# Router logits with 49-pixel blocks of activations as stationary operands, and gates transposed in quarters of the array

### What is the reference?

```python
x = conv2d(fake_quant(x), fake_quant(weight)) + bias          # (32, 64, 56, 56), scales over all images
t = transpose(group_norm(x, gn_scale, gn_bias)).reshape(-1, 64)
probs = softmax(t @ Wg)                                        # 8 experts
topw, topi = top_k(probs, 2);  topw /= topw.sum(-1)
gates = zeros((T, 8)).at[arange(T)[:, None], topi].set(topw)
g = einsum('tc,eci->tei', t, w1) + b1;  u = einsum('tc,eci->tei', t, w3) + b3
ye = einsum('tei,eic->tec', silu(g) * u, w2) + b2
routed = einsum('tec,te->tc', ye, gates)
shared = (silu(t @ sw1 + sb1) * (t @ sw3 + sb3)) @ sw2 + sb2
out = x + routed + shared
```

### What was edited?

The logits are now made in one stage: blocks of 49 pixels are the stationary operand (64 channels by 49 pixels), and the router's 8 columns move. That is 64 matmuls per image, in the four quarters of the array in turn, written to both banks of the step's up slot. `route`, its copy-out and the folding matrix go. The logits stand on 49 rows of each 64, so VectorE's operations keep their 256 elements on 113 partitions. `gate_rows` takes 8 matmuls of 49 columns in two quarters in place of 4 of 98 columns. In the steps of `logits` the first half of the up products waits until the logits are copied out, and image 0's stage waits for three of the four copy-outs of image 1's convolution. Image 0's router runs at steps 0 to 9 in place of 0 to 10.

```diff
-RB = 98
+RB = 49
-TB = TN // RB
+TB = TN // 2 // RB
-ROUTE_AT = [0, 22, of(1, 10), of(2, 10)]
-LOGITS_AT = [2, 24, of(1, 12), of(2, 12)]
+LOGITS_AT = [0, 22, of(1, 10), of(2, 10)]
-TANH_AT = [5, ...; GATES_AT = [7, ...; VALUES_AT = [7, ...; ROWS_AT = [10, ...
+TANH_AT = [4, ...; GATES_AT = [6, ...; VALUES_AT = [6, ...; ROWS_AT = [9, ...
...
             def aux_free(n, what):
                 pe.wait_ge(aux_read, aux_use(n, what))
+                if AUX_AT[n, what] == 0:
+                    pe.wait_ge(conv_read, TILES + 3)
                 if AUX_AT[n, what] > 0:
                     pe.wait_ge(s_done, AUX_AT[n, what])
...
-            def route(n):
-                ...
-                for i in range(2):
-                    for a in range(2):
-                        for j in range(2):
-                            t, to = 2 * i + j, (2 * a + j) * 4 * E
-                            ins = pe.matmul(aux(n, "route")[to:to + 4 * E, 0:TN], wg_sb[a * C:(a + 1) * C, i, :],
-                                            tok[n % 2][a * C:(a + 1) * C, t * TN:(t + 1) * TN],
-                                            start=(i == 0), stop=(i == 1))
             def logits(n):
                 aux_free(n, "logits")
-                pe.wait_ge(aux_read, aux_use(n, "route") + 1)
-                for b in range(TB):
-                    ins = pe.matmul(aux(n, "logits")[0:RB, b * GRP * E:(b + 1) * GRP * E],
-                                    lgT[:, b * RB:(b + 1) * RB], fold_sb[:], start=True, stop=True)
+                for t in range(TILES):
+                    for b in range(TB):
+                        for m in range(2):
+                            for a in range(2):
+                                rows, at = slice(a * C, (a + 1) * C), t * TN + m * TN // 2 + b * RB
+                                ins = pe.matmul(
+                                    u_slot(AUX_AT[n, "logits"])[m * C:m * C + RB, a, (b * TILES + t) * E:(b * TILES + t + 1) * E],
+                                    tok[n % 2][rows, at:at + RB], gstage[rows, :], start=True, stop=True)
...
             def gate_rows(n):
                 for b in range(TB):
-                    ins = pe.matmul(aux(n, "gates")[0:GRP * E, b * RB:(b + 1) * RB],
-                                    gt[:, b * GRP:(b + 1) * GRP, :].rearrange("p g e -> p (g e)"), ident_sb[:],
-                                    start=True, stop=True)
+                    for m in range(2):
+                        rows = slice(m * C, m * C + RB)
+                        ins = pe.matmul(aux(n, "gates")[m * C:(m + 1) * C, b * RB:(b + 1) * RB],
+                                        gt[rows, b * GRP:(b + 1) * GRP, :].rearrange("p g e -> p (g e)"),
+                                        ident_sb[rows, :], start=True, stop=True)
...
             def up_and_second_half(kk):
                 if kk:
                     pe.wait_ge(s_done, kk)
+                if kk in LOGITS_AT:
+                    pe.wait_ge(aux_read, aux_up_to(kk))
                 up(u_slot(kk), kk, UP, 0).then_inc(u_done, 1)
```

More of the change, by code:

```diff
@@ L23 @@
 WP = W + 2
-RB = 98
-BLK = POS // RB
-TB = TN // RB
+RB = 49
+TB = TN // 2 // RB
+RP_ROWS = C + RB
 GRP = 2 * TILES
+BLOCKS = GRP * TB
 STEPS = TILES * NE
@@ L64 @@
 XN_AT = [(), (17, 19), of(1, 4, 6), of(2, 4, 6)]
-ROUTE_AT = [0, 22, of(1, 10), of(2, 10)]
-LOGITS_AT = [2, 24, of(1, 12), of(2, 12)]
-TOP_AT = [(1, 1, 2, 2, 3, 3, 4, 4, 5, 5, 6, 6), (23, 24, 25) + 9 * (26,),
+LOGITS_AT = [0, 22, of(1, 10), of(2, 10)]
+TOP_AT = [(0, 0, 1, 1, 2, 2, 3, 3, 4, 4, 5, 5), (23, 24, 25) + 9 * (26,),
           of(1, 12, 12, 14, 14, 16, 16, 18, 18, 20, 20, 22, 22), of(2, 12, 12, 14, 14, 16, 16, 18, 18, 20, 20, 22, 22)]
[L69 to L72, removed]
+TANH_AT = [4, -1, of(1, 19), of(2, 19)]
+GATES_AT = [6, 26, of(1, 24), of(2, 24)]
+VALUES_AT = [6, 27, of(1, 23), of(2, 23)]
+ROWS_AT = [9, 30, of(1, 28), of(2, 28)]
 QUANT_AT = [(), (), (10, 11), of(1, 6, 8)]
@@ L88 @@
 HIGH, LOW = 0, 1
-PACK = [9 * C, E, 1, 1, 1, 2 * NE, NE, P, RB, GRP * E, E]
+PACK = [9 * C, E, 1, 1, 1, 2 * NE, NE, P, RB, E]
 PACKED = sum(PACK)
@@ L104 @@
 for _n in range(N_IMG):
-    AUX_AT |= {(_n, "mean"): MEAN_AT[_n], (_n, "var"): VAR_AT[_n], (_n, "route"): ROUTE_AT[_n],
+    AUX_AT |= {(_n, "mean"): MEAN_AT[_n], (_n, "var"): VAR_AT[_n],
                (_n, "logits"): LOGITS_AT[_n], (_n, "gates"): ROWS_AT[_n]}
@@ L111, in aux_use, with aux_made @@
     return AUX_ORDER.index((n, what))
+def aux_made(n, what):
+    return sum(1 + (w in ("logits", "gates")) for _, w in AUX_ORDER[:aux_use(n, what) + 1])
 def aux_up_to(kk):
@@ L225, in conv_moe @@
         group_sb = part()
-        ident_sb = part(RB)
-        fold_sb = part()
-        rev_sb = part(RB)
+        ident_sb = part()
+        rev_sb = part(RP_ROWS)
         wq = sb("wq", [P, 3, 3, C])
@@ L233, in conv_moe @@
         w2_sb = sb("w2_sb", [P, NE, C])
-        wg_sb = sb("wg_sb", [P, 2, 4 * E])
         half_sb = sb("half_sb", [P, P])
@@ L273, in conv_moe @@
         tok = [sb(f"tok_{i}", [P, POS]) for i in range(2)]
[L275 to L290, removed]
+        lg = sb("lg", [RP_ROWS, BLOCKS, E])
+        m1 = sb("m1", [RP_ROWS, BLOCKS])
+        m2 = sb("m2", [RP_ROWS, BLOCKS])
+        eq = sb("eq", [RP_ROWS, BLOCKS, E])
+        mx = sb("mx", [RP_ROWS, BLOCKS])
+        oh1 = sb("oh1", [RP_ROWS, BLOCKS, E])
+        oh2 = sb("oh2", [RP_ROWS, BLOCKS, E])
+        lg2 = sb("lg2", [RP_ROWS, BLOCKS, E])
+        dl = sb("dl", [RP_ROWS, BLOCKS])
+        ew = sb("ew", [RP_ROWS, BLOCKS])
+        p1 = sb("p1", [RP_ROWS, BLOCKS])
+        p2 = sb("p2", [RP_ROWS, BLOCKS])
+        gt = sb("gt", [RP_ROWS, BLOCKS, E])
+        gr = sb("gr", [RP_ROWS, BLOCKS, E])
+        gT = sb("gT", [P, TN // 2])
         s_sb = [sb(f"s_{i}", [P, 2, TN]) for i in range(2)]
@@ L340, in conv_moe @@
         conv_w = sem("conv_w")
-        wg_done = sem("wg_done")
         x_used = sem("x_used")
@@ L379, in conv_moe @@
         WE_DMAS = 16 * 2
-        N_CONST = 11
-        WG_PARTS = 2
+        N_CONST = 10
         def wait_bank(engine, kk):
@@ L399, in over_e @@
         def over_e(a):
-            return a[:].unsqueeze(2).broadcast_to([RB, 2 * BLK, E])
-        rev_b = rev_sb[:].unsqueeze(1).broadcast_to([RB, 2 * BLK, E])
+            return a[:].unsqueeze(2).broadcast_to([RP_ROWS, BLOCKS, E])
+        rev_b = rev_sb[:].unsqueeze(1).broadcast_to([RP_ROWS, BLOCKS, E])
         def after(engine, n, j):
@@ L472, in store_gates @@
                 sp.wait_ge(aux_read, aux_use(n, "gates") + 1)
-                sp.dma_start(gates_d[par].rearrange("g e n -> (g e) n"), gT[:]).then_inc(gates_out, 16)
+                for m in range(2):
+                    sp.dma_start(gates_d[par].rearrange("g e (m n) -> m (g e) n", m=2)[m], gT[m * C:(m + 1) * C]
+                                 ).then_inc(gates_out, 16)
             def load_gates(n, par, t):
@@ L479, in load_gates @@
                     sp.dma_start(gb[t % 2][a * C:(a + 1) * C],
-                                 gates_d[par, 2 * t + a].unsqueeze(0).broadcast_to([C, E, TN])
+                                 gates_d[par, TILES * a + t].unsqueeze(0).broadcast_to([C, E, TN])
                                  ).then_inc(gb_in[t % 2], 16)
@@ L502, in body @@
                     store_gates(0, 0)
-                    sp.wait_ge(gates_out, 16)
+                    sp.wait_ge(gates_out, 32)
                     load_gates(0, 0, 0)
@@ L520, in body @@
                     store_gates(p + 1, 1 - par)
-                    sp.wait_ge(gates_out, 16 * (p + 2))
+                    sp.wait_ge(gates_out, 32 * (p + 2))
                     load_gates(p + 1, 1 - par, 0)
@@ L541, in _ @@
             pool.memset(cw[:].bitcast(F32), 0.0).then_inc(consts, 1)
-            pool.memset(wg_sb[:], 0.0).then_inc(consts, 1)
             pool.memset(magic_sb[:], -MAGIC).then_inc(consts, 1)
@@ L547, in _ @@
             pool.wait_ge(consts, N_CONST)
-            for i in range(WG_PARTS):
-                pool.tensor_copy(wg_sb[:, i, i * E:(i + 1) * E], gstage[:]).then_inc(wg_done, 1)
             pool.wait_ge(scale_w, 1)
@@ L636, in aux_copy @@
             def aux_copy(n, what, dst, src):
-                act.wait_ge(aux_done, aux_use(n, what) + 1)
+                act.wait_ge(aux_done, aux_made(n, what))
                 act.activation(dst, src, ACT.Copy).then_inc(aux_read, 1)
             def group_mean(n):
-                act.wait_ge(aux_done, aux_use(n, "mean") + 1)
+                act.wait_ge(aux_done, aux_made(n, "mean"))
                 act.activation(ngmean[:], aux(n, "mean")[:, 0:1], ACT.Copy, scale=-1.0).then_inc(aux_read, 1)
@@ L650, in group_var @@
             def group_var(n):
-                act.wait_ge(aux_done, aux_use(n, "var") + 1)
+                act.wait_ge(aux_done, aux_made(n, "var"))
                 act.activation(gvar[:], aux(n, "var")[:, 0:1], ACT.Identity, bias=eps_sb[:, 0:1]).then_inc(aux_read, 1)
-            def logits_t(n):
```

(58 more changed lines are left out.)

### Where does the old version spend its time?

One profiled execution on the slowest core, in us unless ns is written; L12 is line 12 of the kernel. 1 busy time (PEld: TensorE's weight loads), 2 busy tenths in 40 slices (PEclk: granted clock), 3 DMA queues, 4 the chain that ended last, 5 costly groups with the idle time before them and its releaser, 6 DMA issues.

```text
span 448.3 us, 11424 instructions; the slowest of 8 cores (443.5 to 448.3 us)
## 1 busy us (share of the span) xinstructions
PE 354.3 (79%) x3848; PEld 198.0 (44%) x3848; DVE 313.7 (70%) x398; ACT 207.2 (46%) x295; POOL 193.9 (43%) x210
## 2 busy tenths in 40 slices
PE   0000000899999999999999999998999999999995
PEld 0000000798554448444445754444445444555452
DVE  1677776861786658678779558684797778677767
ACT  1000000065568853676765455663565554555551
POOL 6000420000011674888746436623566672466652
PEclk9999999999999999999999999999999999999998
DMA  7999999831006674156646420651064256233700
GB/s 208 321 334 344 327 336 322 271 83 68 1 11 146 143 200 110 37 128 152 147 110 163 107 57 20 146 138 35 1 164 113 51 135 157 46 90 76 163 21 19
DMA packets 11479, 61.67 MB, mean 138 GB/s; under 512 B 1568, under 2 KB 4128, under 8 KB 9248
## 3 DMA queue, kind: packets, MB, share of 16 engines
q1 hardware_dynamic: 10992, 59.01, 48.8%
q10 hardware_dynamic: 432, 1.94, 1.5%
HBM read 54.93 MB, written 3.61 MB: 131 GB/s over the span
## 4 chain that ended last, share of the span: by engine, by line
PE 71%; DMA 14%; DVE 7%; issue 6%; ACT 1%; SPq 1%; POOL 0%; DVEq 0%; ACTq 0%; POOLq 0%
PE slot L1261 40%; PE ye L1269 19%; DMA amring<-in_x 14%; PE slot L1111 8%; DVE amall L820 2%; PE slot L1178 1%; PE slot L1189 1%; DVE h L1019 1%; PE slot L1199 1%; DVE amall L851 1%; DVE prod L1043 0%; SPq L435 0%; ACT s L755 0%; DVE prod L1060 0%; DVE acc L1054 0%
## 5 line engine op out<-in xcount | busy, mean ns | idle before, releaser
L1261 PE MATMUL slot<-tok,mstage 64*64 64x392 f32 x2304 | 287.8, 492 | 3.1 <-issue 2.3
L1269 PE MATMUL ye<-h,w_sb 64*64 64x392 f32 x1136 | 205.4, 489 | 1.8 <-issue 1.6
L1019 DVE SCALAR_TENSOR_TENSOR h<-slot,packed,s 128x784 f32<-128x784 f32 x144 | 148.7, 1033 | 56.0 <-PE slot L1261 45.9
L755 ACT ACTIVATE s<-slot,packed 128x784 f32<-128x784 f32 x144 | 131.7, 915 | 105.2 <-PE slot L1261 103.5
L1261 PEld LDWEIGHTS slot<-tok,mstage 64*64 64x64 f32 x2304 | 128.2, 132 | 93.0 <-issue 72.9
L1269 PEld LDWEIGHTS ye<-h,w_sb 64*64 64x64 f32 x1136 | 80.3, 133 | 50.5 <-issue 41.3
L590 POOL TENSOR_TENSOR pprod<-yes,amring 128x392 f32<-128x392 f32 x62 | 63.9, 1030 | 51.6 <-ACT yes L765 51.2
L608 POOL TENSOR_TENSOR acc<-acc,pprod 128x392 f32<-128x392 f32 x62 | 63.9, 1031 | 12.7 <-POOL pprod L590 11.2
L820 DVE TENSOR_REDUCE amall<-amring 128x1 f32<-128x1568 f32 x28 | 50.0, 1785 | 18.2 <-DMA amring<-in_x 18.2
L608 POOL TENSOR_TENSOR acc<-acc,prod 128x392 f32<-128x392 f32 x39 | 40.1, 1028 | 48.1 <-DVE prod L1060 32.1
L1043 DVE SCALAR_TENSOR_TENSOR prod<-ye,packed,amring 128x392 f32<-128x392 f32 x49 | 30.6, 625 | 31.9 <-PE ye L1269 31.7
(11 more groups left out here) (112 smaller groups left out, 202.6 us busy)
## 6 DMA issues: line engine op xcount, KB each, us to landing
amring<-gates_d SPq DMA_DIRECT2D x32, 784.0 KB, 9.1
amring<-in_x SPq DMA_DIRECT2D x29, 784.0 KB, 7.8
out<-acc SPq DMA_DIRECT2D x16, 196.0 KB, 9.4
xin<-in_x SPq DMA_DIRECT2D x3, 784.0 KB, 8.0
q_oth<-q_own SPq DMA_DIRECT2D x6, 391.5 KB, 5.6
amring<-in_x SPq DMA_DIRECT2D x3, 392.0 KB, 6.6
mstage<-in_w ACTq DMA_DIRECT2D x1, 1152.0 KB, 7.7
packed<-in_consts ACTq DMA_DIRECT2D x1, 456.0 KB, 8.4
```

Source lines behind the costliest of these rows:

```text
L755: act.activation(s_sb[kk % 2][:], g_slot(kk)[:, :, 0:TN], ACT.Silu, bias=b13_sb[:, expert_of(k), 0:1]).then_inc(s_done, 1)
L1019: dve.scalar_tensor_tensor(h_sb[kk % H_RING][:], u_slot(kk)[:, :, 0:TN], b13_sb[:, expert_of(k), 1:2], s_sb[kk % 2][:], ALU.add, ALU.mult) ...
L1261: ins = pe.matmul(out[half, a, 0:TN], mstage[rows, expert_of(k), w, half], tok[p % 2][rows, t * TN:(t + 1) * TN], start=True, stop=True)
L1269: ins = pe.matmul(down_bank(kk)[a * C:(a + 1) * C, 0:TN], w2_sb[rows, expert_of(kk % STEPS), :], h_sb[kk % H_RING][rows, a, :], start=(r = ...
```

### What were the times without the change?

| what | before |
|---|---|
| time, median of 3 | 451.66 us |
| time of the profiled execution | 450.04 us |
| its span on the slowest core | 448.3 us |
| TensorE busy, page | 354.3 us (79%) |
| VectorE, ScalarE, GpSimd busy | 313.7, 207.2, 193.9 us |
| share of TensorE's lines in the chain that ended last | 71% |
| start to start of the hidden layer, undisturbed step (182.12 to 184.09) | 1.97 us |
| the same over image 1's `route` step (157.37 to 161.17) | 3.80 us |
| the same over image 1's `logits` step (163.15 to 166.99) | 3.84 us |
| the same over image 1's `gate_rows` step (186.07 to 189.12) | 3.05 us |
| image 0: `route` begins, first gate products begin | 108.89, 110.34 us |
| image 0: hidden layer of steps 1 and 2 (over `logits`), of steps 9 and 10 (over `gate_rows`) | 113.82 to 117.21, 131.61 to 134.23 us |
| ScalarE's copy-out of conv tile 2 of image 1 ends | 109.64 us |

### Faster or slower?

The edit cost 2.2% of the run time.

The changed kernel takes 460.38 us (median of 4 runs, 458.9 to 461.51) against 451.67 us before: ratio 1.0223, 95% interval 1.0196 to 1.025. It is 8.7 us slower. Comparisons here leave out executions in which the cores of a die (0 to 3, 4 to 7) showed a lower clock than the rest, and where only such executions exist, the cores of the other die are compared.

What follows compares the result with a forecast made beforehand. The prediction took TensorE to bound the kernel from the first expert step on. Savings of 1.5 us in the router stages and 0.6 us in `gate_rows` made about 2 us less: 449.6 us, range 445.5 to 454.

Steps and rivals of the forecast that it cites:

- TensorE bounds the kernel and whatever stands between two steps lengthens it: From the first expert step on: an undisturbed step takes 1.97 us, and anything put between steps adds to it.
- The 128 short passes cost 2.0 us per image: New logits stage: 32 rounds of four passes in the array's quarters, 0.06 to 0.07 us per round, 2.0 us.
- The prediction's strongest rival: Logits stage: short passes don't overlap, 0.05 us each, 6.4 us per image, ending near 467 us; slower overall had 0.20.
- The stage costs 2.8 us with its empty pipe and the wait for the copy-out: New logits stage: 2.0 us of passes, 0.6 us empty time ahead, 0.2 us waiting before the up products.
- Image 0 loses 0.8 us by waiting for the convolution's copy-out: Image 0's stage: 0.8 us lost to this wait, the second stage saved; nothing in the sum.
- `gate_rows` gets 0.1 to 0.2 us shorter: The `gate_rows` step of each image: 0.1 to 0.2 us saved per image, 0.6 us in the sum.
- The sum: 2 us less: Whole kernel: 1.5 us from the router stages plus 0.6 us, about 2 us less.
- the 0.9 us that image 1 was to save: Image 1's router steps: old `route` and `logits` cost 1.83 + 1.87 us, the new stage 2.8 us; 0.9 us saved.
- The rest of the sum: Savings of 0.9 us on image 1, 0.3 us each on images 2 and 3, nothing on image 0, plus `gate_rows`.
- image 2, forecast 0.3 us shorter: Image 2's router steps: old `route` and `logits` cost 3.06 us, the new stage 2.8 us; 0.3 us saved.

### Why was the prediction wrong?

The main cause of the outcome: the new stage puts 256 TensorE instructions into 1.6 us, and the engine then runs out of fetched instructions. It stands still for 3.6 us in image 1, 4.7 us in image 2 and 1.6 us in image 3 on the slowest core, and the granted clock falls to half behind the first two, for 6.8 us each. Its other standstills, 4.1 us, are no more than the 4.4 us that the kernel before had on its slowest core. With the 64 short products replaced by 10 wide ones that keep TensorE no shorter, and nothing else changed, the kernel took 450.8 us, level with the kernel before (450.7 us beside it). With the short products alone added to the kernel before, unread, in images 1 to 3, it took 466.6 us, where their own time would make 458.

- *TensorE bounds the kernel and whatever stands between two steps lengthens it.* Right. The rise is found in those steps: the steps around the router's products (20 to 24, 46 to 48, 82 to 84) grew by 5.4, 7.3 and 1.3 us on the slowest core, and the other differences, `gate_rows` and image 0 among them, take about 3 us off that again, which leaves the 10.9 us of the span.
- *The 128 short passes cost 2.0 us per image.* Nearly: they took 1.65 us where nothing stopped them, less than forecast. The prediction's strongest rival, 0.05 us per pass one after another and 467 us in all, did not happen: a pass came every 0.013 us. Whether that is the quarters working side by side was not tested.
- *The stage costs 2.8 us with its empty pipe and the wait for the copy-out.* As a mechanism right, and close in size: where the instructions came in time the step was 2.3 to 3.3 us longer than an ordinary one (10 wide products: 2.9, 2.6, 2.7 us; short ones with all gate loads cut: 2.3 to 2.7 us in image 1, 3.0 to 3.3 us in image 2).
- *Image 0 loses 0.8 us by waiting for the convolution's copy-out.* Wrong, a misreading: the copy-out ending at 109.64 us in the table above is the fourth, and the wait is for three. The stage began right behind the convolution (108.56 us; `route` before 108.89 us), and the first hidden layer came 3.5 us later in both kernels. So image 0, which the sum had at nothing, gained: from its first to its 14th hidden layer it took 27.0 to 27.1 us in place of 28.3.
- *`gate_rows` gets 0.1 to 0.2 us shorter.* More in images 1 to 3: the step got 0.35 to 0.65 us shorter, with 2.7 us busy in place of 3.4; in image 1 a step behind it gave 0.3 us back.
- *The sum: 2 us less.* This is the step that failed. It priced passes and waits and left out what the passes need to be issued: 256 instructions at once. The profile held the sign, five waits "<-issue" of 0.5 to 1.8 us in the kernel before, at the same kind of block end; the prediction never asked where they came from. One of them, 0.57 us, stood in image 1's `logits` step, and so the 0.9 us that image 1 was to save by the old steps' price was for the most part this standstill: without it, on the other cores, the two old steps cost 2.9 us and not 3.7.
- *The rest of the sum.* Near in total, in part by luck. With the gate loads cut to one expert of eight in both kernels (the products then use stale values), four cores at nearly full clock took 438.1 to 440.4 us in the changed kernel and 439.9 to 441.2 us in the kernel before. Away from image 3's router steps the changed kernel was some 2.7 us shorter, but 1.4 us of that is image 0, which the sum had at nothing, and image 2, forecast 0.3 us shorter, was no shorter.

That the fetch waits behind the gate loads is shown for image 2: with the loads cut the transfer started 1.0 us after its boundary and not 5.3, and the standstill and the low clock went. With the two loads ahead of image 1's stage cut too, they went for image 1 as well. In image 3 a standstill stayed without any gate load in the way: the two block ends are 1.8 us apart there, TensorE stood still for 1.0 to 1.5 us, and the router's steps took 0.9 to 4.0 us longer than in the kernel before with the same cut. So the late fetch makes the standstill long, and 256 instructions at once are enough for a short one. The clock has a share of its own: of two cores with the same standstill of 1.24 us there, the one that then ran 3.4 us at half clock took 1.6 us longer for the step. In the changed kernel itself the step after image 2's stage took 3.53 us at the low clock against 1.97 us.

What stays open: whether the same short products spread over several steps would keep the gain, and how much moving the block ends alone, away from the large loads, would change. Neither was tried.

### What carries over to other kernels?

Count instructions, not only columns: an fp32 product is two loads and two matmuls in the trace, and when a stage issues 256 of them in 1 to 2 us while large loads run, price one late fetch, here 1 to 5 us and often a stretch of half clock behind it. Idle time marked "issue" at the same instruction number on every core, one block of 256 apart, is the mark of it. If it is there before the change, ask how the change moves or multiplies it.

### What did the runs show of the hardware that was not expected?

- Short products in four quarters are quick: 128 passes of 8 columns over 49 loaded ones took 1.65 us, about 0.05 us per round of four.
- In these traces the next block's transfer started once a block boundary was passed: 0.1 to 10 us later with the gate loads whole, mostly under 5 us with all of them cut; the few that started sooner lie at long waits around a convolution. It took mostly 0.9 to 1.5 us, and a waiting TensorE went on 1.2 to 1.7 us after it. Every long standstill ended with the transfer that had started after the boundary before it, so TensorE had one block of 256 instructions ahead and no more.
- A standstill of 1.24 us in the same place, image 3's stage with the gate loads cut, was followed by 3.4 us at half clock on one core and by full clock on another.
- The kernel before paid for this as well: with all gate loads but the first two cut from 784 to 98 KB (the products then use stale values) it took 444.1 us in place of 450.7, and its standstills at block ends were gone, but for 0.56 us on two cores. How much of these 6.6 us is the fetch and how much other traffic was not separated.
